# Cross-attention and routed experts on one core: the first routing one step sooner, and the last batch's turns laid among the first experts

**Trace summary.** How to read it: one execution, slowest core, us unless ns; L and a number is a source line. 1 busy time by engine, 2 the same in 40 slices (tenths; PEclk the granted TensorE clock), 3 DMA queues, 4 the chain that set the end, 5 groups by cost and what they waited for, 6 DMA issues and landing times. The chain is left out here.

```text
span 355.1 us, 9215 instructions
## 1 busy us (share of the span) xinstructions
PE 328.0 (92%) x3308; PEld 284.1 (80%) x3308; DVE 159.1 (45%) x365; ACT 136.6 (38%) x427; POOL 153.6 (43%) x386
## 2 busy tenths in 40 slices
PE   6899999999999999767796999999999999999991
PEld 5677778877777787555796889999999999999990
DVE  1658777777777768993354111111111211111110
ACT  2455555555555555411332042333223322332220
POOL 5686766666666644635214712332223221211121
PEclk9999999999999999987898999999999999999997
DMA  5990444444400000065034875545555566335200
GB/s 174 318 348 13 151 149 149 150 149 150 150 31 31 32 31 31 30 211 172 36 120 161 311 250 202 179 169 208 217 202 178 167 194 236 133 143 167 93 2 0
DMA packets 28700, 51.89 MB, mean 146 GB/s; under 512 B 3117, under 2 KB 18607, under 8 KB 28528
## 3 DMA queue, kind: packets, MB, share of 16 engines
q1 hardware_dynamic: 24720, 43.00, 35.1%
q0 software_dynamic: 2944, 8.13, 8.1%
q10 hardware_dynamic: 992, 0.17, 0.3%
HBM read 45.01 MB, written 7.21 MB: 147 GB/s over the span
## 5 line engine op out<-in xcount | busy, mean ns | idle before, releaser
L480 ACT ACTIVATE hT<-bank,b_sb 128x128 f32<-128x128 f32 x184 | 52.6, 369 | 111.4 <-PE bank L1025 111.1
L1025 PEld LDWEIGHTS bank<-xeT,w_slot 128*128 128x128 f32 x736 | 87.6, 196 | 2.6 <-issue 1.6
L1025 PE MATMUL bank<-xeT,w_slot 128*128 128x128 f32 x736 | 88.3, 279 | 1.2 <-issue 1.2
L1040 PE MATMUL bank<-w_sb,hT 128*128 x368 | 84.0, 382 | 0.0
L1040 PEld LDWEIGHTS bank<-w_sb,hT 128*128 128x128 f32 x368 | 68.9, 192 | 8.7
L355 POOL DMA_INDIRECT out<-y_sb,scatter_i x23 | 23.1, 1004 | 110.3 <-DVE y_sb L764 109.3
L424 ACT ACTIVATE k_pair<-bank,bk_pair,own 128x128 f32<-128x128 f32 x64 | 24.1, 456 | 48.5 <-PE bank L850 48.5
L749 DVE COPY xeT<-bank 128x256 f32<-128x256 f32 x23 | 9.8, 424 | 73.5 <-PE bank L1009 73.5
L576 DVE TENSOR_REDUCE peaks<-bank 128x4 f32<-128x512 f32 x64 | 39.8, 685 | 0.7 <-PE bank L808 0.5
L445 ACT ACTIVATE probsT<-bank 128x512 f32<-128x512 f32 x64 | 33.0, 602 | 17.9 <-PE bank L886 17.9
L764 DVE TENSOR_TENSOR y_sb<-gathered,bank 128x256 f32<-128x256 f32 x23 | 9.7, 421 | 55.7 <-PE bank L1040 55.7
(11 more groups left out here) (134 smaller groups left out, 406.5 us busy)
## 6 DMA issues: line engine op xcount, KB each, us to landing
w_slot<-in_w SPq DMA_DIRECT2D x23, 1024.0 KB, 5.6
w_sb<-in_w SPq DMA_DIRECT2D x8, 1024.0 KB, 5.8
records<-record SPq DMA_DIRECT2D x16, 256.0 KB, 2.1
gathered<-in_x SPq DMA_DIRECT2D x3, 512.0 KB, 7.5
gathered<-in_ctxT SPq DMA_DIRECT2D x3, 512.0 KB, 7.3
b_sb<-in_b SPq DMA_DIRECT2D x1, 1024.0 KB, 9.2
gathered<-records,gather_i POOLq DMA_INDIRECT x23, 4.4
out<-y_sb,scatter_i POOLq DMA_INDIRECT x23, 2.4
```

What stands on the lines that cost most here:

```text
L480: ins = a.activation(hT[:, s % 2, c], H_BANK[s % 2][c // 4][:, P * (c % 4):P * (c % 4 + 1)], ACT.Gelu, bias=b1_sb[:, bass.ds(e * FC + c, 1)])
L1025: ins = t.matmul(H_BANK[s % 2][f // 4][:, P * (f % 4):P * (f % 4 + 1)], w1_slot[:, s % 2, c, P * f:P * (f + 1)], xeT[:, s % 2, c], start=( ...
L1040: ins = t.matmul(Y_BANK[s % 2][:, 0:D], hT[:, s % 2, c], w2_flat[:, bass.ds(e * (FC * D) + c * D, D)], start=(c == 0), stop=(c == FC - 1))
```

**Timings so far.**

- median of 3 runs: 358.72 us (357.27 to 1145.75)
- the profiled execution: 356.86 us
- its span, first to last instruction: 355.1 us
- TensorE busy: 328.0 us (92%)
- VectorE, GpSimd, ScalarE busy: 159.1, 153.6, 136.6 us
- mean granted clock of TensorE: 0.976 of full speed

**Task.**

```python
# x: 16 batches x 128 tokens x 256; ctx the same; 16 heads of 16; 8 experts, 256 -> 1024 -> 256; all fp32
x = x + attention(layernorm(x), ctx) @ Wo.T + bo          # softmax per head, per batch
n = layernorm(x)
expert = argmax(n @ wr + br)                              # one expert for each token
h = gelu(n @ w1[expert] + b1[expert])
out = x + h @ w2[expert] + b2[expert]
```

**Patch.** The first stage moves one step up: `choose(0)` to step 12, `count_ranks(0)` and `find_places(0)` to step 13, the places, the slots and `choose_tokens(0)` to step 14, `name_tokens(0)` and the gathers to step 15. ScalarE copies the ranks and the early ids out of PSUM; GpSimd names and codes the early slots, in place of VectorE; VectorE makes all of the early one-hot places, in two parts. `fold` is three linked additions; `find_places(0)` also takes over the two operations that make the tile counts. It stands after `weigh(12)` and ahead of `residual(12)`. The router's product moves from behind Q to between the sums and K, into `V_BANK`, and `project_v` waits for ScalarE's copy of its result. Batch 13's `turn_x1` moves behind the last values, and `project_o(15)`, the last routes and transposes move in between quarters of `up(0)` and `up(1)`. Nine transposes of the identity (`keep_busy`) are added in step 15. ScalarE in place of VectorE copies the first three slots' turned rows, and loads the gelu table ahead of them. The diff, with semaphore names, waits and renamed helpers left out where they say nothing more:

```diff
@@ gpsimd
...
+            def name_early_slots():
...
+                pool.wait_ge(sm["tiles_done"], 1)
+                g.tensor_scalar(gap[:], tiles[:], -1.0, float(TILES), ALU.mult, ALU.add)
+                link(g.tensor_tensor(ends[:, 0, PAD:], tiles[:], used[:, 0:E], ALU.subtract))
+                for k, shift in enumerate((1, 2, 4)):
+                    link(g.tensor_tensor(ends[:, k + 1, PAD:], ends[:, k, PAD:], ends[:, k, PAD - shift:PAD + E - shift], ALU.add))
+                for s in range(EARLY):
+                    ins = g.tensor_scalar(past[:, s], ends[:, 3, PAD:], float(s), 1.0, ALU.is_le, ALU.mult)
+                link(ins)
+                fold(slot_e[:, 0:EARLY], past)
+                g.tensor_scalar(slot_e_i[:, 0:EARLY], slot_e[:, 0:EARLY], float(E - 1), 0.0, ALU.min, ALU.add)\
+                    .then_inc(sm["slots_done"], 1)
+            def code_early_slots():
...
+                link(g.tensor_tensor(past_gap, past, gap[:].unsqueeze(1).broadcast_to(by_slot), ALU.mult))
+                fold(slot_sum[:, 0:EARLY], past_gap)
+                g.tensor_tensor(slot_code[:, 0:EARLY], slot_sum[:, 0:EARLY], slot_f[:, 0:EARLY], ALU.add).then_inc(sm["slots_coded"], 1)
...
                 if live(b + 3):
                     normalize_x(b + 3)
+                if b == FIRST + 4:
+                    name_early_slots()
+                if b == FIRST + 5:
+                    pool.wait_ge(sm["ids_taken"], 1)
+                    link(g.tensor_scalar(gather_i[:, 0:EARLY], ids[:, 0:EARLY], -1.0, 0.0, ALU.add, ALU.max))
...
+                    for s in range(EARLY):
+                        gather(s)
                 if live(b - 2):
                     normalize_x1(b - 2)
                 if live(b + 1):
                     own_queries(b + 1)
+                if b == FIRST + 4:
+                    code_early_slots()
                 add_bo(b)
-                if b == NB - 2:
-                    place_rows(0)
...
-            gather(0)
-            gather(1)
             normalize_x1(NB - 2)
-            gather(2)
             normalize_x1(NB - 1)
@@ scalar
+                if b == FIRST + 5:
+                    act.wait_ge(sm["ids_ready"], 1)
+                    a.copy(ids[:, 0:EARLY], IDS[0][:, 0:EARLY]).then_inc(sm["ids_taken"], 1)
+                if live(b - 3):
+                    take_logits(b - 3)
+                if b == FIRST + 3:
+                    act.wait_ge(sm["rank_ready"], 1)
+                    a.copy(early_ranks[:], RANKS[0][:, 0:(FIRST + 1) * E]).then_inc(sm["rank_saved"], 1)
                 if live(b + 1) and b > 0:
                     take_k(b + 1)
...
+            a.activation(warm[:], minus_half[:], ACT.Gelu)
+            take_x2T(NB - 3)
+            take_xe(0)
+            take_xe(1)
             take_logits(NB - 3)
             take_x2T(NB - 2)
-            take_logits(NB - 2)
...
                 gelu(0, 0, reg)
+                take_logits(NB - 2)
+                take_x2T(NB - 1)
                 gelu(0, 1, reg)
-                take_x2T(NB - 1)
+                take_logits(NB - 1)
...
@@ vector
+                if b == FIRST + 4:
+                    place_rows(0, 0, FIRST // 2)
                 shift_queries(b)
...
-                if b == NB - 3:
+                if b == FIRST + 2:
                     choose(0)
...
+                if b == FIRST + 3:
+                    find_places(0, early_ranks)
+                if b == FIRST + 4:
+                    place_rows(0, FIRST // 2, FIRST)
+                    choose_tokens(0)
                 if live(b - 1):
                     residual(b - 1)
...
@@ tensor
                 scores(b)
+                if b == FIRST + 5:
+                    name_tokens(0, IDS[0])
...
+                if b == FIRST + 3:
...
+                    count_ranks(0, RANKS[0])
+                if live(b - 3):
...
+                    route(b - 3)
                 if live(b + 1):
                     project_k(b + 1)
                 turn_peaks(b)
+                if b == NB - 1:
+                    keep_busy(5)
...
                 if live(b + 2) and b > 0:
                     project_q(b + 2)
-                if live(b - 3):
-                    route(b - 3)
-                if live(b - 2):
+                if b == NB - 1:
+                    keep_busy(4)
+                elif live(b - 2):
                     turn_x1(b - 2)
...
             weigh_values(NB - 1)
-            route(NB - 3)
-            turn_x1(NB - 2)
-            project_o(NB - 1)
-            route(NB - 2)
+            turn_x1(NB - 3)
...
                 turn_xe(0)
                 turn_xe(1)
-                up(0)
+                up(0, 0, 4)
+                project_o(NB - 1)
+                route(NB - 3)
+                turn_x1(NB - 2)
+                up(0, 4, 8)
+                route(NB - 2)
+                up(1, 0, 2)
                 turn_x1(NB - 1)
-                up(1)
+                up(1, 2, 4)
+                route(NB - 1)
+                up(1, 4, 8)
+                pe.wait_ge(sm["logits_taken"], NB)
+                count_ranks(1, RANKS[1])
                 turn_xe(2)
-                route(NB - 1)
-                down(0, reg0, (0,))
-                pe.wait_ge(sm["logits_taken"], NB)
-                count_ranks(1, M_BANK)
-                down(0, reg0, (1,))
-                up(2, (0,))
-                name_tokens(1, M_BANK)
-                up(2, (1,))
+                down(0, reg0)
+                up(2, 0, 6)
+                name_tokens(1, IDS[1])
+                up(2, 6, 8)
                 down(1, reg1)
```

More of the change, by code:

```diff
@@ L226, in _ @@
             load_down_weights(0)
-            for b in range(FIRST + 3):
+            for b in range(FIRST + 2):
                 save_record(b)
@@ L243, in _ @@
                 load_up_weights(1)
-                for b in range(FIRST + 3, NB):
+                for b in range(FIRST + 2, NB):
                     save_record(b)
@@ L482, in gelu, with take_xe @@
                 ins.then_inc(sm["gelu_done"], 1)
+            def take_xe(s):
+                act.wait_ge(sm["xeT_ready"], s + 1)
+                a.copy(xeT[:, s % 2], V_BANK[:, 0:D].rearrange("p (c s) -> p c s", c=KC)).then_inc(sm["xeT_taken"], 1)
             for b in range(NB):
@@ L496, in _ @@
                     take_q(b + 2)
-                if live(b - 2):
+                if live(b - 2) and b < NB - 1:
                     take_x2T(b - 2)
@@ L714, in _ @@
                     stats_x(3)
-                if b == NB - 2:
-                    find_places(0, V_BANK)
-                if b == NB - 1:
-                    place_rows(0)
+                if b == FIRST + 4:
+                    place_rows(0, 0, FIRST // 2)
                 shift_queries(b)
@@ L768, in _ @@
                 dve.wait_ge(sm["slots_done"], 1)
-                take_xe(0)
-                take_xe(1)
                 add_b2(0)
                 add_b2(1)
-                take_xe(2)
                 choose(1)
-                find_places(1, M_BANK)
-                place_rows(1)
+                find_places(1, RANKS[1])
+                place_rows(1, FIRST, STAGES[1][2])
                 count_tiles(1)
@@ L810, in scores, with sum_probs, keep_busy @@
                 ins.then_inc(sm["s_ready"], 1)
+            def sum_probs():
+                for i in range(PAIR):
+                    for j in range(STRIPS):
+                        ins = t.matmul(U_BANK[STRIP * j:STRIP * (j + 1), D:2 * D], ones_pair[:, i],
+                                       probsT[:, j, i::PAIR], start=(i == 0), stop=(i == PAIR - 1))
+                return ins
+            def keep_busy(turns):
+                for _ in range(turns):
+                    t.transpose(K_BANK[:, 0:P], ident[:], ident[:])
             def weigh_values(b):
@@ L824, in weigh_values @@
                                      start=(i == 0), stop=(i == PAIR - 1))
-                for i in range(PAIR):
-                    for j in range(STRIPS):
-                        ins = t.matmul(U_BANK[STRIP * j:STRIP * (j + 1), D:2 * D], ones_pair[:, i],
-                                       probsT[:, j, i::PAIR], start=(i == 0), stop=(i == PAIR - 1))
-                ins.then_inc(sm["av_ready"], 1)
+                sum_probs().then_inc(sm["av_ready"], 1)
             def route(b):
                 pe.wait_ge(sm["x2T_taken"], b + 1)
-                wait_for(pe, "k_taken", b + 5)
+                wait_for(pe, "q_taken", b + 5)
+                wait_for(pe, "k_taken", b + 4)
                 wait_for(pe, "logits_taken", b)
@@ L836, in route @@
                     pe.wait_ge(sm["wr_in"], 16)
[L837 removed]
+                bank = (V_BANK if b < NB - 3 else K_BANK if b < NB - 1 else M_BANK)[:, D:D + E]
                 for c in range(KC):
@@ L1010, in turn_xe, with up @@
                 ins.then_inc(sm["xeT_ready"], 1)
-            def up(s, halves=(0, 1)):
-                if halves[0] == 0:
+            def up(s, first=0, last=FC):
```

(3 more changed lines are left out.)

121 lines of the change are left out of this document (67 added, 54 removed).

**After the run.** New time over old: 0.962, so faster.

The changed kernel takes 344.76 us (median of 4 runs, 344.3 to 344.92) against 359.11 for the kernel before in the same comparison: a ratio of 0.962 [0.959, 0.965], faster. One of the four runs of the kernel before took 1145.75 us, in a slow state, and the ratio leaves it out. In a second comparison it was 344.62 (6 runs, 344.25 to 345.67) against 356.78, a ratio of 0.965 [0.962, 0.968]. The profiled execution is 344.3 us with a span of 342.4, where before it was 356.86 and 355.1.

The account below looks back on a forecast made before the run. TensorE, 92% busy, was taken as the bound, with 11.8 us idle and 4.8 of slow clock from 142 to 201. The walk's 11.9 off 356.86 gave 345.0, or 346.8 on the median of 358.72; range 342.5 to 352.

Parts of the forecast that it names:

- The walk: Following the chain of last arrivals from step 13: slot 3's turn at 188.7 instead of 200.62, 11.9 us sooner.
- Find_places: In its new place on VectorE, with two operations more, it takes 1.8 to 3.0 us; 0.1 wait taken for the values.
- The router's move: Route between sums and K: 0.37 us each, waits of 0.15 in step 13, a little in 14, nothing in 3 to 12.
- Rival 3: project_v waits behind ScalarE in each of steps 3 to 15, 1.2 us or more late: 362 us, chance 0.03.
- GpSimd's naming: Twelve small GpSimd operations, some 3 us from 139.4 to 142.4, costing nothing; about 1.5 us lost if each costs twice.
- rival 2: VectorE's and GpSimd's chains come late in steps 13 to 15 and the second stage: 349 to 352 us, chance 0.15.
- The second stage: A turn, a down and six eighths of an up, 6.7 us, cover VectorE's 6.4 chain; name_tokens(1)'s 2.72 wait goes.
- The clock: Nine transposes in step 15's waits keep TensorE at the full clock at no cost; 4.8 us of slow clock go.
- Rival 1: The clock falls all the same in step 15: 2.3 us for a long fall, 348.0 to 350.5 us, chance 0.2.
- Accounts: TensorE, 142 to 201 us: of 11.8 idle some 4 remain, 4.8 of slow clock go: 12.6 us gained.
- the 39% of the forecast: Share of time lost at the low clock, from values taking 1.77 for 1.08; on 12.2 us of work, 4.8 us.
- The forecast's base: 345.0 from the profiled execution's 356.86; set against the median of runs, 358.72, it is 346.8 us.

Follow-up runs that it names:

- the run without cover: The changed kernel with name_tokens(1) ahead of up(2) instead of after six eighths of it: 346.87 us.
- the old tail: The changed kernel with TensorE's and ScalarE's order behind the last values as in the kernel before: 351.58 us, ratio 0.983.

**Why the prediction was right.**

The walk held station by station. Counted from the scores of step 13 (130.64 in the walk, 130.18 in the trace), in microseconds:

| | walk | trace |
|---|---|---|
| scores(14) | 9.46 | 9.50 |
| values(13) | 10.56 | 10.57 |
| shifted scores(14) | 15.56 | 15.24 |
| project_o(13) | 17.66 | 17.36 |
| shifted scores(15) | 24.26 | 23.91 |
| project_o(14) | 26.36 | 26.03 |
| last values | 28.06 | 27.77 |
| first up product | 31.56 | 31.15 |
| name_tokens(1) | 49.46 | 49.51 |
| slot 3's turn | 58.06 | 57.80 |

1. **Find_places** took its lower end: 138.21 to 140.09, 1.88 us of the 1.8 to 3.0, and the wait of 0.1 for the values of 13 is none. This and a first part of place_rows of 0.82 put the chain 0.3 ahead of the walk.
2. **The router's move** I put at nothing in steps 3 to 12. In its new place a route takes 68.93 - 68.46 = 0.47 to the next start, not 0.37, and a step 9.24 instead of 9.19: 0.05 in each, some 0.5 in all, mis-sized but small. It is the one place where the prediction fails by its own word: it called itself wrong if the loop's steps came out longer than before. The table hides it, since both columns start at step 13. That undoing it gains nothing shows where it goes: a sooner TensorE meets slot 3's gather. Rival 3's wait of V behind ScalarE is not there.
3. **GpSimd's naming** took 138.88 to 142.20, 3.3 us for "some 3". It cost VectorE a little that I had not seen: a wait of 0.15 for the codes, the sign that I had named for rival 2, and 0.45 more in the operation behind it (last section).
4. **The second stage.** Its cover, from the end of the rank products (172.64) to name_tokens(1) (179.69), was 7.05, not 6.7, because down(0) waits 0.40 for the gelu; its tokens were chosen at 179.0, 0.7 ahead of TensorE. Between up's quarters the waits were 0.35 and 0.17, for 0.45 and 0.5. The step was right, and the run without cover prices it: 2.25.
5. **The clock.** The step that I chose against the Trainium skill's rule held: 1.00 in every window from 142 to 188.4. The rows it stood on, are what nine traces of twelve show, not all. Rival 1's mechanism is real, in five of eight runs of the kernel without the nine transposes, and 2.3 was the price I gave for one fall as long as the first; it is 2.6 between the two groups of runs.
6. **Accounts.** "Some 4" us of idle time remain: 3.9. The slow clock was 4.8 by the 39% of the forecast, at most 6.1. The same stretch of the kernel without the nine transposes, in its short run, holds 41.53 of work; with some 0.35 of rank products that now lie ahead of it, 47.22 - 41.53 - 0.35 = 5.3 went. That is a little more than I took: the 1.77 behind the 39% ends in products at the full level (the granted clock rises near 163.8), and the same values wholly at the lower one take 1.94 for 1.08, 44%, which makes 5.4 of the 12.2. The transposes put 42.47 - 41.53 = 0.9 back as work in what would be idle time.
7. **The forecast's base.** On the profiled execution's basis the forecast was 345.0, and that execution took 344.3, 0.95 of it by first scores that come at a different time in every execution. The 346.8 came from the median of three runs, 358.72; later medians of the kernel before are 356.78, 357.65 and 357.01. Most of the 2 us between 346.8 and 344.8 is that base, not the gain.

What the traces don't settle is why the same wait of 0.97 lets the clock fall in one execution and not in another.

**What to carry to other kernels.**

Where an in-order engine stands in short waits and then works at a lower clock, price both: here 7.9 us of waits carried some 5 of slow work behind them, and putting back 2.9 us of waits cost 7.7 with the old tail, where the clock fell, but 1.95 cost only 2.1 to 2.25 without cover, where it did not. Work that is already in the queue (projections, routes, part of an expert's products) is the first filler for such waits; where there is none, a few transposes of the identity cost nothing here and kept the clock. When the chain gets shorter, look at what it arrives at next: here a gather, for which slot 3's turn waited 0.32 to 0.54 in two versions; in one it took back the whole of a gain of 0.4.

**What the runs showed of the hardware.**

**The granted clock in the first records is not the clock.** Without the starting transposes it reads 1.00 while K's products run at half their rate:

```profile
6.80:9.00 2.20, 2.13 (x10) 2.16 (x11) 0.61 (x2) 0.37 (x1) 1.94 (x10) 1.00 0.99 307
```

The changed kernel's second profiled execution reads 1.00 there too, with K's products at 1.91. At the start of a span durations are the evidence, not that column.

**VectorE and GpSimd hold each other up, operation by operation.** VectorE's and GpSimd's timelines of step 14:

```profile
147.40 0.81 DVE L712 TENSOR_TENSOR gathered<-iota_row,place 128x640 f16<-128x640 f32 x1
148.37 0.63 DVE L757 TENSOR_TENSOR hit<-code,slot_code 128x30 f32<-128x30 f32 x1 [0.15 <-POOL slot_code L380]
```

```profile
147.35 0.19 POOL L357 TENSOR_TENSOR slot_sum<-fold 128x3 f32<-128x3 f32 x1
147.62 0.65 POOL L380 TENSOR_TENSOR slot_code<-slot_sum,slot_f 128x3 f32<-128x3 f32 x1
148.23 0.72 POOL L337 TENSOR_TENSOR gathered<-gathered,bo_all 128x256 f32<-128x256 f32 x1
```

GpSimd's three-element sum takes 0.65, not 0.19, and ends with VectorE's place_rows (148.27 and 148.21); then VectorE's hit of 30 elements takes 0.63 and ends with GpSimd's add_bo (149.00 and 148.95). Where VectorE names the slots, with no GpSimd work beside it, the hit takes 0.18. The nine other traces in which GpSimd names them show the same, 0.65 or 0.66 and 0.62 or 0.63. The Trainium skill (SBUF — State Buffer, SBUF: two separate sides) states that the two share a pair of ports, which an instruction of GpSimd, or one of VectorE with two SBUF inputs beside a GpSimd instruction that reads SBUF, holds to its end while the other stands; these ends agree with it.
